# Strassen-form products on one TensorE: high and low parts of x side by side in 512-column matmuls, and one weight form by accumulating transfers

### What is the reference?

```python
# x (8, 512, 2048), weight (8, 2048, 2048), A (8, 2048, 16), B (8, 16, 2048), all float32
w = weight[itok]                                 # one adapter a batch
x = x + einsum('bsi,boi->bso', x, w)
Bx = einsum('bni,bri->bnr', x, B[itok])
x = x + einsum('bnr,bor->bno', Bx, A[itok])      # scaling is 1
```

### What was edited?

In batches 1 to 7 the first group runs in a new order (P6, the row before's P4, the next row's P1, P5), and the first P1 of a batch stands inside the batch before. The two x parts lie side by side in one tile `form`, and a paired product writes hi-by-hi and hi-by-lo into the two halves of one bank with one 512-column matmul for each k. The low-weight matmuls stay at 256 columns, in the left half. The right half is copied out by ScalarE and added to the left by VectorE. P6 starts on top of the negated bank of P1, P5 on top of the bank of P6, by bank-to-bank copies of ScalarE; P4 goes on in P6's bank. For rows 1 to 6 P4's weight tile is not loaded and added: an accumulating transfer issued by GpSimd adds it in HBM-to-SBUF flight to P6's tile. Signs of the x sums change to suit. Slots, load order and waits now come from a plan computed over all units.

```diff
+def paired(g):
+    return UNIT[g][0] > 0 and UNIT[g][2] in ("P1", "P6", "P5", "P4")
...
+    units = row(0, "P6") + row(1, "P1") + row(0, "P5")
+    for j in range(1, OT):
+        units += row(j, "P6") + row(j - 1, "P4") + (row(j + 1, "P1") if j + 1 < OT else []) + row(j, "P5")
+    units += row(OT - 1, "P4")
...
+        ADD_STEP[g] = g - (7 if kind == "P5" and b > 0 else 3)
...
+SUMMED = [g for g, (b, j, kind) in enumerate(UNIT) if kind == "P4" and b > 0 and 0 < j < OT - 1]
...
-        form_hi = [sb(f"form_hi{i}", KT * HALF_TOK, f32r) for i in range(7)]
-        form_lo = [sb(f"form_lo{i}", KT * HALF_TOK, f32r) for i in range(7)]
+        form = [sb(f"form{i}", KT * TOKENS, f32r) for i in range(7)]
...
             def product(g):
...
-                    for n, x in enumerate((form_hi[f], form_lo[f])):
-                        last = nc.tensor.matmul(out, w_hi[u % 2][:, k * P:(k + 1) * P],
-                                                x[:, k * HALF_TOK:(k + 1) * HALF_TOK],
...
+                    if paired(g):
+                        last = nc.tensor.matmul(pair_bank(g), weights, form[f][:, k * TOKENS:(k + 1) * TOKENS],
+                                                start=begins, stop=False, skip_group_check=True)
...
+            def copy_p1(g):
+                b, j, kind = UNIT[g]
+                act.wait_ge(unit_done, g + 3)
...
+                bank_released(place(b, j, "P6"))
+                nc.scalar.activation(pair_bank(place(b, j, "P6")), pair_bank(g), COPY, scale=-1.0).then_inc(p1_copied, 1)
+            def copy_right(g):
+                act.wait_ge(unit_done, g + 3)
+                copy(home(g), right_bank(g)).then_inc(right_copied, 1)
+            def copy_nu(g):
+                b, j, kind = UNIT[g]
+                act.wait_ge(unit_done, g + 3)
+                bank_released(place(b, j, "P5"))
+                copy(pair_bank(place(b, j, "P5")), pair_bank(g)).then_inc(nu_copied, 1)
...
+            def sum_w(g, who):
+                b, j, kind = UNIT[g]
+                kh, oh = QUAD_OF[kind]
+                pool.wait_ge(w_lo_ready, SOURCE[g] + 1)
+                nc.gpsimd.dma_start(raw_of(g)[:, :], wT[bass.ds(who, 1), kh, oh, j, :, :]
+                                    .rearrange("a p n -> p (a n)"), accum_op=ADD).then_inc(w_summed[SUMMED.index(g) % 2], 16)
...
             def evict(g):
...
+                elif b > 0:
+                    dve.wait_ge(right_copied, RIGHT_NO[g])
+                    add(home(g), bank(g), home(g)).then_inc(evicted, 1)
```

More of the change, by code:

```diff
@@ L28 @@
 ADD_KINDS = ("P5", "P6", "P4", "P7")
+SEEDED = ("P2", "P3")
 A11, A12, A21, A22 = 0, 1, 2, 3
@@ L33 @@
 TAIL_SCALAR = (2, 5)
[L35 to L41, removed]
 WARM = 19
-TA_AFTER = {6: 0, 10: 1, 14: 2, 18: 3, 22: 4, 26: 5, 29: 6, 32: 7}
+TA_AFTER = {6: 0, 10: 1, 13: 2, 17: 3, 21: 4, 25: 5, 28: 6, 31: 7}
@@ L45 @@
 TA_COPY = {u + 1: j for u, j in TA_AFTER.items()}
-A_HI = {2: 0, 7: 1, 11: 2, 15: 3, 19: 4, 23: 5, 27: 6, 30: 7}
+A_HI = {2: 0, 7: 1, 11: 2, 14: 3, 18: 4, 22: 5, 26: 6, 29: 7}
 A_LO = {u + 1: j for u, j in A_HI.items()}
 A_LOAD = {u - 3: j for u, j in A_HI.items() if j > 0}
[L49 to L71, removed]
@@ L74, in place @@
-def place(b, j, kind):
[L76 to L85, removed]
@@ L88, in slot @@
[L88 to L99, removed]
+Y_STORE = [{36 + 3 * j: j for j in range(OT - 1)}, {35 + 3 * j: j for j in range(OT - 1)}]
+Y_HI = [{36 + 3 * j: j for j in range(OT - 1)} for _ in range(2)]
+Y_LO = [{u + 1: j for u, j in table.items()} for table in Y_HI]
+BX_AFTER = [{38 + 3 * j: j for j in range(OT - 1)}, {38 + 3 * j: j for j in range(OT - 2)}]
@@ new lines, with units_of, row @@
+LAST_Y_HI = {34 + 2 * j: j for j in range(OT)}
+LAST_Y_LO = {35 + 2 * j: j for j in range(OT)}
+LAST_BX = {35 + 2 * j: j for j in range(OT)}
+LAST_C11 = {49 + j: j for j in range(OT - 2)}
+LAST_C11_BX = {50 + j: j for j in range(OT - 3)}
+LAST_TA = {51: (0, 1), 52: (2, 3), 53: (4, 5), 54: (6, 7)}
+LAST_ADD = {52: (0, 1), 53: (2, 3), 54: (4, 5)}
+def units_of(b):
+    def row(j, *kinds):
+        return [(b, j, kind) for kind in kinds]
+    ending = row(OT - 1, "P7", "P2") + [(b + 1, 0, "P1")] + row(OT - 1, "P3")
+    if b == 0:
+        units = row(0, "P1") + row(1, "P1") + row(0, "P2") + row(2, "P1") + row(1, "P2") + row(3, "P1")
+        for j in range(OT):
+            units += row(j, *(("P5", "P6", "P4") if j < 4 else ("P1", "P5", "P6", "P4")))
+        for j in range(OT - 1):
+            units += row(j, *(("P7", "P3") if j < 2 else ("P2", "P7", "P3")))
+        return units + ending
+    units = row(0, "P6") + row(1, "P1") + row(0, "P5")
+    for j in range(1, OT):
+        units += row(j, "P6") + row(j - 1, "P4") + (row(j + 1, "P1") if j + 1 < OT else []) + row(j, "P5")
+    units += row(OT - 1, "P4")
+    if b == LAST:
+        for j in range(OT):
+            units += row(j, "P7", "P3")
+        return units + [(b, j, "P2") for j in range(OT)]
+    for j in range(OT - 1):
+        units += row(j, "P2", "P7", "P3")
+    return units + ending
@@ new lines, with kind_of, bank_numbers @@
+ROWS = [units_of(b) for b in range(BATCH)]
+UNIT = [which for units in ROWS for which in units]
+START = [sum(len(units) for units in ROWS[:b]) for b in range(BATCH)]
+PLACE = {which: g for g, which in enumerate(UNIT)}
+N = len(UNIT)
+def place(b, j, kind):
+    return PLACE[b, j, kind]
+def kind_of(g):
+    return UNIT[g][2] if 0 <= g < N else None
+def paired(g):
+    return UNIT[g][0] > 0 and UNIT[g][2] in ("P1", "P6", "P5", "P4")
+def bank_numbers():
+    banks, seeded = [], 0
+    for g, (b, j, kind) in enumerate(UNIT):
+        if b == 0:
+            banks.append(3 if (j, kind) == (OT - 1, "P3") else g % 4)
+        elif b == LAST and kind in ("P2", "P7", "P3"):
+            banks.append(g % 4)
+        elif kind in ("P1", "P7"):
+            banks.append(0)
+        elif kind == "P5":
+            banks.append(1)
+        elif kind in ("P6", "P4"):
+            banks.append(2 + j % 2)
+            seeded = 0
+        else:
+            banks.append(1 if seeded == 15 else (1, 2, 3)[seeded % 3])
+            seeded += 1
+    return banks
@@ new lines, with before_in_bank @@
+BANK = bank_numbers()
+FILLS_BANK = [max(g for g in range(len(ROWS[0])) if BANK[g] == n and UNIT[g][2] not in SEEDED) for n in (1, 2, 3)]
+def before_in_bank(g):
+    return max([n for n in range(g) if BANK[n] == BANK[g]], default=None)
+HOME_OF = {"P1": 0, "P4": 1, "P5": 2}
+EVICTED, SEED_NO, RIGHT_NO, P1_NO, NU_NO = {}, {}, {}, {}, {}
+counted = 0
+for g, (b, j, kind) in enumerate(UNIT):
+    if b == 0 and kind == "P6":
+        EVICTED[g], EVICTED[place(0, j, "P5")] = counted + 1, counted + 2
+        counted += 2
+    elif kind == "P4" or (b > 0 and kind in ("P1", "P5")):
+        EVICTED[g] = counted + 1
+        counted += 1
+    elif kind == "P7":
+        EVICTED[g] = counted + 2
+        counted += 2
+    if kind in SEEDED:
+        SEED_NO[g] = len(SEED_NO) + 1
+    if kind == "P1":
+        P1_NO[g] = len(P1_NO) + 1
+    if paired(g) and kind in HOME_OF:
+        RIGHT_NO[g] = len(RIGHT_NO) + 1
+    if paired(g) and kind == "P6":
+        NU_NO[g] = len(NU_NO) + 1
@@ L102, in row_seeded @@
+NU_STEP = {}
+for g, (b, j, kind) in enumerate(UNIT):
+    if kind == "P6" and b > 0:
+        NU_STEP[max(g, before_in_bank(place(b, j, "P5")) or 0) + 1] = g
 def row_seeded(b, j):
[L104 to L110, removed]
+    return SEED_NO[place(b, j, "P3")]
 EYE_STEP = {0: -4, 1: -3, 3: 1, 5: 3, 7: 4, 10: 7}
-EYE_AT = {(0, step): u for u, step in EYE_STEP.items()}
@@ L115 @@
[L115 to L133, removed]
+ADD_STEP, SOURCE = {}, {}
@@ new lines @@
+for g, (b, j, kind) in enumerate(UNIT):
+    if kind in ADD_KINDS:
+        SOURCE[g] = place(b, j, {"P5": "P1", "P6": "P5", "P4": "P6", "P7": "P3"}[kind])
+        ADD_STEP[g] = g - (7 if kind == "P5" and b > 0 else 3)
+    if kind in EYE_KINDS:
+        EYE_STEP.setdefault(g, place(b, j, "P7") - 3 if kind == "P3" else g - (4 if b == 0 else 3))
+SUMMED = [g for g, (b, j, kind) in enumerate(UNIT) if kind == "P4" and b > 0 and 0 < j < OT - 1]
+for g in SUMMED:
+    del ADD_STEP[g]
+USED_BY = {source: g for g, source in SOURCE.items()}
@@ new lines, with at_step, needed @@
+KIND_ORDER = ("P1", "P5", "P6", "P4", "P7", "P3")
+def at_step(steps, step):
+    return sorted((g for g in steps if steps[g] == step), key=lambda g: KIND_ORDER.index(kind_of(g)))
+W_FORM = {}
+for step in range(-4, N):
+    for g in at_step(EYE_STEP, step):
+        W_FORM["eye", g] = len(W_FORM) + 1
+    for g in at_step(ADD_STEP, step):
+        W_FORM["add", g] = len(W_FORM) + 1
+def needed(g):
+    kind = kind_of(g)
+    if kind in ("P5", "P4", "P7"):
+        return ADD_STEP[g]
+    return EYE_STEP[g] if kind in EYE_KINDS else g - 2
@@ new lines, in free_step, with plan_loads @@
+def free_step(g):
+    if USED_BY.get(g) in SUMMED:
+        return USED_BY[g] - 1
+    return max(g - 1, ADD_STEP[USED_BY[g]] if g in USED_BY else -1)
```

(215 more changed lines are left out.)

369 lines of the change are left out of this document (169 added, 200 removed).

### Where does the old version spend its time?

The page is one execution under the profiler, slowest core; times in us unless marked ns, Lnnn a source line. Parts: engine busy times, 40 slices in busy tenths (PEclk is TensorE's granted clock), DMA queues, the critical chain, the costliest instruction groups (busy, mean ns, idle before and its releaser), DMA issues.

```text
span 1413.9 us, 29339 instructions
## 1 busy us (share of the span) xinstructions
PE 1392.0 (98%) x11203; PEld 1371.4 (97%) x11203; DVE 1311.5 (93%) x1628; ACT 828.1 (59%) x1135; POOL 51.8 (4%) x64
## 2 busy tenths in 40 slices
PE   8999999999999999999999999999999999999997
PEld 7999999999999999999999999999999999999997
DVE  7999999989999899998999988999999999999975
ACT  6346655566555665556655576555765566655563
POOL 0000000000000000000000000000000000000000
PEclk9999999999999999999999999999999999999998
DMA  7777879988798987998869988799878998788943
GB/s 270 266 253 237 288 247 277 273 259 293 233 296 264 300 269 213 300 271 288 276 216 298 267 293 266 237 279 272 292 258 245 279 278 287 244 265 261 261 150 120
DMA packets 111819, 368.92 MB, mean 261 GB/s; under 512 B 12096, under 2 KB 25408, under 8 KB 111680
## 3 DMA queue, kind: packets, MB, share of 16 engines
q1 hardware_dynamic: 103040, 335.59, 69.7%
q0 software_dynamic: 8064, 29.36, 12.3%
q10 hardware_dynamic: 576, 2.10, 0.4%
HBM read 304.09 MB, written 62.91 MB: 260 GB/s over the span
## 4 chain that ended last, share of the span: by engine, by line
PE 76%; issue 12%; DVE 5%; DMA 4%; ACT 1%; POOL 0%; POOLq 0%; SPq 0%; ACTq 0%; DVEq 0%
PE tb L1025 47%; PE tb L1032 24%; PE bx L972 3%; DMA outT<-y 2%; DVE w_lo L700 2%; PE ta L985 2%; DVE w_raw L697 1%; DMA kept<-xT 1%; DVE form_lo L700 1%; ACT w_hi L439 1%; DVE x_first L697 0%; ACT form_hi L439 0%; POOL outT L680 0%; DVE kept L700 0%; DVE kept L697 0%
## 5 line engine op out<-in xcount | busy, mean ns | idle before, releaser
L1025 PE MATMUL tb<-form_hi,w_hi 128*128 128x256 f32 x3584 | 879.5, 283 | 6.6 <-ACT tb L439 4.2
L1025 PE MATMUL tb<-form_lo,w_hi 128*128 128x256 f32 x3584 | 878.8, 283 | 0.0
L439 ACT ACTIVATE w_hi<-w_raw 128x1024 fp32r<-128x1024 f32 x448 | 473.9, 1058 | 472.4 <-PE tb L1025 413.1
L1025 PEld LDWEIGHTS tb<-form_hi,w_hi 128*128 128x128 f32 x3584 | 686.5, 192 | 13.2 <-ACT tb L439 5.5
L1025 PEld LDWEIGHTS tb<-form_lo,w_hi 128*128 128x128 f32 x3584 | 686.9, 192 | 5.2
L700 DVE TENSOR_TENSOR w_lo<-w_raw,w_hi 128x1024 fp32r<-128x1024 f32 x448 | 543.6, 1220 | 40.7 <-ACT w_hi L439 39.1
L1032 PE MATMUL tb<-form_hi,w_lo 128*128 128x256 f32 x3584 | 504.4, 283 | 4.7 <-DVE w_lo L700 4.6
L1032 PEld LDWEIGHTS tb<-form_hi,w_lo 128*128 128x128 f32 x3584 | 462.4, 192 | 6.6 <-DVE w_lo L700 6.5
L697 DVE TENSOR_TENSOR w_raw<-w_raw 128x1024 f32<-128x1024 f32 x256 | 312.0, 1219 | 0.0
L700 DVE TENSOR_TENSOR form_lo<-kept,form_hi 128x1024 fp32r<-128x1024 f32 (+2 forms) x82 | 91.3, 1115 | 6.6 <-ACT form_hi L439 6.4
L680 POOL DMA_DIRECT2D outT<-y x56 | 48.6, 868 | 1278.2 <-ACT y L439 1278.2
(11 more groups left out here) (55 smaller groups left out, 542.5 us busy)
## 6 DMA issues: line engine op xcount, KB each, us to landing
w_raw<-wT SPq DMA_DIRECT2D x448, 512.0 KB, 5.1
kept<-xT SPq DMA_DIRECT2D x64, 512.0 KB, 6.2
outT<-y SPq DMA_DIRECT2D x56, 512.0 KB, 6.7
outT<-y POOLq DMA_DIRECT2D x56, 512.0 KB, 8.0
x_first<-xT SPq DMA_DIRECT2D x46, 512.0 KB, 6.2
a_raw<-aT SPq DMA_DIRECT2D x56, 128.0 KB, 5.7
outT<-kept SPq DMA_DIRECT2D x16, 256.0 KB, 2.6
x_first<-xT ACTq DMA_DIRECT2D x2, 512.0 KB, 4.2
```

Of the source, the lines that this page charges most:

```text
L439: return nc.scalar.activation(out, in_, COPY)
L1025: last = nc.tensor.matmul(out, w_hi[u % 2][:, k * P:(k + 1) * P], x[:, k * HALF_TOK:(k + 1) * HALF_TOK], start=k == 0 and n == 0 and kind ...
```

### How long did it take before?

| what | value |
| --- | --- |
| median of three runs | 1417.02 us |
| profiled execution, its own time | 1415.66 us |
| span of its trace | 1413.9 us |
| TensorE busy, matmuls | 1392.0 us (98%), 11203 |
| VectorE busy | 1311.5 us (93%) |
| ScalarE busy | 828.1 us (59%) |
| GpSimd busy | 51.8 us (4%) |
| granted TensorE clock, mean | 0.996 |
| idle time ahead of the products with w_hi, form_hi | 6.6 us |
| idle time ahead of the products with w_lo | 4.7 us |
| weight tiles loaded, each 512 KB | 448, 5.1 us from issue to landing |
| accumulating transfers to the output, each 512 KB | 56, 8.0 us from issue to landing |

### What happened to the run time?

The kernel now needs 1.2% less time.

| kernel | median, us | lowest to highest, us | ratio to the kernel before, 95% interval |
| --- | --- | --- | --- |
| before | 1417.20 (4 runs) | 1414.60 to 1418.31 | |
| after | 1399.49 (4 runs) | 1399.28 to 1400.36 | 0.9880 (0.9865 to 0.9895) |

The change makes the kernel 17.7 us faster, 1.2%. The span of the trace falls from 1413.9 to 1397.8 us, the profiled execution's own time is 1399.41 us.

The account below looks back on a forecast made before the run. The prediction took TensorE to set the pace, with VectorE close behind. From 1417 us it took 17 us for paired matmuls and added 3 us for waits, giving 1403 us, range 1389 to 1418.

Parts of the forecast that it names:

- the 17 us entered: TensorE, first group, batches 1 to 7: 1,792 pairs become single 512-column matmuls, saving 13 to 27 us, taken as 17.
- The 3 us set aside for waits: ScalarE's added copies stand between TensorE products with a unit or more of slack; 3 us allowed for waits.
- VectorE's relief as "enough": VectorE, first group: six adds of 1.22 us fewer a batch, 7.3 of 94.70 us, enough for a stage some 3 us shorter.
- The transfer engines: DMA queues, first group: six sums a batch add about 9 us to a stage, share from 0.85 to about 0.95.
- the strongest way to a slower kernel: Transfer engines fill, 42 sums and loads land late, 0.7 us TensorE wait each, 29 us, near 1430 us; slower: 0.13.
- four units, about 12 us: First group: time from the release of P6's tile to the need for P4's sum, some four units.
- Batch 0 as it was: Batch 0, like group 2, was to stay as it is, with no change in time.

### Why was the prediction right?

The kernel before took 1417.2 us, the kernel after 1399.5 us; forecast were 1403 us and a range of 1389 to 1418.

**The cause, and its size.** TensorE set the pace: one unit of 24 products of 256 columns followed the next after 2.88 us with no pause. The forecast priced a pair at 7.5 ns (from the matmuls with B, four of 512 columns in 0.93 us) to 15 ns (from those with A) less than twice 0.120 us, leaned to the first and entered 17 us. The 15 ns was a misreading. It came from 2.37 us less 16 products of 0.120, but these products start 0.119 us apart; the two matmuls with A themselves start 0.47 us ahead of the next product (557.58 to 558.05 us in the kernel before), 0.235 us each, and that saves 5 ns a pair. So the rows held 5 to 7.5 ns a pair, 9 to 13 us in all, and it was luck that the 17 us entered lay nearer to what came. The paired matmuls take 0.230 us, less than either. The trace after shows units of 2.795 us, 19 us over 224 units. The direct proof: with every pair done as two 256-column matmuls, and all else of the change kept, the kernel took 1416.1 us where the changed kernel took 1397.9 us on the same chip. Those 18.2 us are nearly the whole gain (18.9 us on that chip), 10.2 ns for each of 1,792 pairs. In the traces one batch in the middle follows the next after 169.64 us with the pairs and 172.21 us with the pairs split, 10.0 ns a pair. The main cause of the measured outcome is the lower cost of one 512-column matmul against two of 256 columns.

The Trainium skill, page "TensorE: Matmul & The Clock Gate", section "Back-to-back issue gap", gives for the warm clock a gap of N / 2.4 + 2.5 ns for an isolated matmul, and for a sustained stream of weight loads and matmuls 131 ns at 512 columns. As an estimate by the page's isolated gap a pair would save one constant, 2.5 ns, 4.5 us in all. The trace agrees with neither figure: it has 120 ns for 256 columns and 230 ns for 512, at a granted clock of 1.00 in the window (2.4 GHz), and 9 to 10 ns saved a pair.

**The 3 us set aside for waits.** The step was that the ScalarE copies between products would hold TensorE up by some 3 us. This is the term of the sum that was mis-sized: it measured about nothing. With the pairs split and all else of the change kept, the kernel took 1416.1 us beside 1416.8 for the kernel before on that chip (ratio 0.9996, interval 0.9986 to 1.0005), and a batch in the middle takes 172.21 us beside 172.16 (173.0 in two of six). So the rest of the change, waits and relief together, came to no more than 0.8 us of gain; hence 14 us forecast, 17 less 3, and 17.7 measured. A small price shows only without the relief. With the pairs split and the 42 adds back on VectorE, so with the new order and the bank copies alone, the kernel took 1418.7 us, 2.7 us over the kernel before on its chip. Its trace has one wait of TensorE for a bank copy, 0.5 us, so the copies between products are not what most of the 2.7 us are. One part is seen: 0.8 us of idle time ahead of the first product into `bx_second` in the last batch, which every kernel with the new order has and the kernel before has not. The rest was not taken apart.

**VectorE's relief as "enough".** The step was that six adds fewer a batch let a shorter unit pass. Right, and needed rather than a spare margin. With the pairs kept and the adds done by VectorE, VectorE was busy 88.82 us of 90, TensorE had 3.8 us more of idle time for low weight parts, and the kernel took 1406.0 us. With these adds cut from 1.22 to 0.29 us and still no transfer summing, it took 1399.9 us, and a batch in the middle takes 169.64 us as in the changed kernel. The same relief is worth 2.7 us when a unit lasts 2.88 us and some 6 to 8 us when it lasts 2.80 (from times on two chips; by the batches of the traces 0.20 and 0.79 us for each of seven): here the shorter unit of TensorE made the engine behind it count for more. Without the relief the pairs gave 12.7 us, not 18.

**The transfer engines.** The step was a share of about 0.95 in the first group and, as the strongest way to a slower kernel, late sums at 0.7 us each. The share came out at 0.94; the loads landed after 5.7 us instead of 5.1, the sums after 8.5 us. No paired matmul has idle time ahead of it. The forecast gave a sum four units, about 12 us, from the release of its tile to the need. The slowest of the 42 landed 12.5 us after its issue, so that room was just used up at times. The waits of ScalarE for landed weight tiles, after:

```profile
ACT w_hi L554 <- DMA w_raw<-wT: 3.0, 4, 1.6
```

Four waits, 3.0 us in the whole run, all of them for tiles of the sums; TensorE has no listed idle time between 137 and 1,320 us, where they lie.

**Batch 0 as it was.** Nearly. In the trace the first product with B starts at 137.3 us where it started at 136.0. In traces of the same kernel again and of its variants, whose opening is the same or nearly so, it starts anywhere from 135.9 to 137.3 us. So a loss of up to 1.3 us that the forecast did not have is possible, and not shown.

### What carries over to other kernels?

When one engine is busy without a pause, price the change in starts of its instructions: the same columns in half as many matmuls were worth about 10 ns for each that fell away. The trace of the kernel before held the price of a 512-column matmul to within 1 to 2% (0.2325 and 0.235 us for 0.230), but a saving is a small difference of such prices, and there the same error was a quarter to a half of it. Read such an interval from start to start, not by taking other products off a longer stretch. Then ask which engine is second: in the first group VectorE was busy 94.70 us of 96, so a shorter unit and the work taken from VectorE belong together, and their gains do not add up from separate runs. A DMA share of 0.94 did no harm here, with each sum issued some four units before its use, and with nothing to spare for the slowest.

### What was not expected of the hardware?

A 256-column matmul starts every 120 ns and a 512-column one every 230. As an estimate from these two, 256 further columns cost 110 ns, and each matmul costs 10 ns beside its columns, which is what a pair saves. The 512-column matmuls with B and with A take 0.2325 and 0.235 us in the same stream, so the price isn't one of width alone. Whether the weight load in front of each matmul or the start of the matmul itself holds these 10 ns was not separated: each pair drops one of both.

A sum into SBUF costs the DMA engines more than a plain load. As an estimate, the accumulating queue's share grew from 12.3% of 1413.9 us to 20.6% of 1397.8 us, 114 us of all engines for 42 tiles, 2.7 us each, where the plain queue takes 64.0% of 1397.8 us for 314.61 MB, 1.5 us for a tile of 0.52 MB on the mean. The kernel that loads the 42 tiles plainly and cuts VectorE's adds short runs at the same pace, with shares of 12.1% and 69.6% of 1397.4 us. Against it the sums add 119 us and the loads they replace save 78 us: 2.8 us for a sum, 1.9 us for the load. VectorE's own operations did not get slower beside GpSimd's 42 further transfer issues: its low-part subtraction takes 1221 ns on the mean, 1220 before.
